# First cross attention of a Perceiver block: other dummies at the start, and two small matmuls moved behind the scores

### What does this kernel compute?

```python
Q_char = _linear(char_emb, Wq_c, bq_c)           # char_emb = layernorm(x), 4 x 32 x 128
K_sub  = _linear(subword_emb, Wk_s, bk_s)        # subword_emb = ctx, 4 x 512 x 128
V_sub  = _linear(subword_emb, Wv_s, bv_s)
scores = jnp.einsum('bqh,bkh->bqk', Q_char, K_sub) * scale
char2sub = jnp.einsum('bqk,bkh->bqh', jax.nn.softmax(scores, axis=-1), V_sub)
...
sub2char = ...                                    # the other direction, interpolated back to 32 tokens
gate = jax.nn.sigmoid(jnp.einsum('blh,oh->blo', jnp.concatenate([char2sub, sub2char], -1), Wg) + bg)
return gate * char2sub + (1 - gate) * sub2char    # and x = x + this
```

### What was edited?

Three short bfloat16 dummies are put between the dummies and the wait for the constants (`head_in`). The scores of batches 0 and 1 go ahead of the two matmuls of the query bias, which now stand in the loop, behind the wait for the second half of the context and ahead of batch 2. The matmul of the doubled residual goes behind the transposes of the first half of the probabilities. The one dummy ahead of the scores is dropped.

```diff
-FILL = dict(start=6, s0=1, x=4, y5=1, v3=1, s3=3, o3=2)
+FILL = dict(start=6, x=4, y5=1, v3=1, s3=3, o3=2)
...
             t.wait_ge(s["blank"], 1)
             fill(0, FILL["start"])
+            t.wait_ge(s["blank16"], 1)
+            for _ in range(3):
+                mm(PS[:, 0, 0:P], blank16[:], blank16[:])
             t.wait_ge(s["head_in"], 16)
...
             mix(B_BANK, for_all(bvd[:, 0:1]), ident, start=True)
-            mm(PS[:, 5, 2 * P:2 * P + 1], yT[:], mqk[:, P:P + 1], stop=False)
-            mm(PS[:, 5, 2 * P:2 * P + 1], for_all(cv(C_BQC)), cv(C_BKS), start=False).then_inc(s["qbk_mm"], 1)
-            t.wait_ge(s["bvd"], 3)
-            mix(B_BANK, ident, x0d[:])
-            fill(0, FILL["s0"])
             t.wait_ge(s["qpT"], 1)
             for b in range(B):
                 if b % 2 == 0:
                     t.wait_ge(s[f"ctxT{b // 2}_in"], 16)
+                if b == 2:
+                    mm(PS[:, 5, 2 * P:2 * P + 1], yT[:], mqk[:, P:P + 1], stop=False)
+                    mm(PS[:, 5, 2 * P:2 * P + 1], for_all(cv(C_BQC)), cv(C_BKS), start=False).then_inc(s["qbk_mm"], 1)
                 last = mm(PS[b * L:(b + 1) * L, 0, :], qpT[:, b * L:(b + 1) * L], ctxT[:, b * NCTX:(b + 1) * NCTX])
...
                 last.then_inc(s["p0_turned"], 1)
                 if h == 0:
                     gate(for_all(cv(C_BVS)), w0[:, W_GC])
+                    t.wait_ge(s["bvd"], 3)
+                    mix(B_BANK, ident, x0d[:])
```

### What does the profiler show before the change?

How to read it: one execution, slowest core, us unless ns; L and a number is a source line. 1 busy time by engine, 2 the same in 40 slices (tenths; PEclk the granted TensorE clock), 3 DMA queues, 4 the chain that set the end, 5 groups by cost and what they waited for, 6 DMA issues and landing times.

```text
span 108.2 us, 2606 instructions
## 1 busy us (share of the span) xinstructions
PE 100.4 (93%) x979; PEld 83.7 (77%) x979; DVE 68.3 (63%) x219; ACT 50.0 (46%) x134; POOL 13.6 (13%) x41
## 2 busy tenths in 40 slices
PE   6999899999999999999999896989898979999991
PEld 6792777788699999999998454555686758999990
DVE  0411646595674966657775679798986496585562
ACT  5120632448654643244673589595920440652210
POOL 2601004401040200002212210101003000200000
DMA  2899999999999920000000000000000000000000
GB/s 44 257 365 403 391 302 411 421 424 417 443 417 415 389 98 3 0 0 6 0 0 3 0 0 0 6 0 0 0 6 0 0 0 6 0 0 0 6 0 24
DMA packets 3339, 14.22 MB, mean 131 GB/s; under 512 B 504, under 2 KB 1152, under 8 KB 2432
## 3 DMA queue, kind: packets, MB, share of 16 engines
q1 hardware_dynamic: 3328, 14.06, 33.7%
HBM read 13.99 MB, written 0.07 MB: 130 GB/s over the span
## 4 chain that ended last, share of the span: by engine, by line
PE 71%; DVE 14%; DMA 6%; ACT 2%; issue 2%; SPq 2%; POOL 1%; DVEq 0%
PE PS L998 65%; DVE nmx L688 7%; DMA ctxT<-in_early 6%; PE PS L1314 3%; DVE ctxN L698 1%; PE PS L1179 1%; DVE ex L510 1%; ACT xe L943 1%; DVE mx L508 1%; DVE m L445 1%; POOL rs L345 1%; DVE ctxT L698 1%; ACT vb L861 1%; ACT e L879 1%; PE PS L1111 0%
## 5 line engine op out<-in xcount | busy, mean ns | idle before, releaser
L998 PE MATMUL PS<-yT,wab 128*128 128x128 f32 x120 | 14.8, 276 | 0.0
L936 ACT ACTIVATE sa<-PS,head 128x128 f32<-128x128 f32 x32 | 9.3, 367 | 11.0 <-PE PS L998 11.0
L998 PEld LDWEIGHTS PS<-yT,wab 128*128 128x128 f32 x120 | 14.0, 192 | 0.1
L943 ACT ACTIVATE xe<-PS,nmx 128x512 f32<-128x512 f32 x16 | 10.8, 686 | 4.2 <-DVE nmx L688 4.2
L1314 PEld LDWEIGHTS PS<-head,xe 128*128 128x128 f32 x64 | 6.7, 140 | 6.9 <-ACT xe L943 5.4
L1314 PE MATMUL PS<-head,xe 128*128 128x128 f32 x64 | 10.0, 283 | 2.1 <-ACT xe L943 1.0
L688 DVE TENSOR_REDUCE nmx<-PS 128x1 f32<-128x512 f32 x16 | 9.9, 684 | 2.3 <-PE PS L998 2.3
L616 DVE SCALAR_TENSOR_TENSOR hT<-PS,head,sa 128x128 f32<-128x128 f32 x28 | 8.0, 343 | 3.5 <-ACT sa L936 1.8
L998 PE MATMUL PS<-blank 128*128 128x128 f32 (+1 forms) x41 | 8.4, 339 | 1.0 <-POOL blank L332 1.0
L998 PE MATMUL PS<-wdn,hT 128*128 128x128 f32 x64 | 8.4, 277 | 0.0
L345 POOL TENSOR_TENSOR rs<-mv,half 128x1 f32<-128x1 f32 x7 | 4.0, 571 | 32.9 <-DVE mv L404 30.6
(11 more groups left out here) (250 smaller groups left out, 189.9 us busy)
## 6 DMA issues: line engine op xcount, KB each, us to landing
wab<-in_wab SPq DMA_DIRECT2D x4, 1024.0 KB, 16.0
wgu<-in_wgu SPq DMA_DIRECT2D x1, 2304.0 KB, 25.0
wdn<-in_wdn SPq DMA_DIRECT2D x4, 512.0 KB, 16.8
wdo<-in_wdo SPq DMA_DIRECT2D x1, 1152.0 KB, 27.3
ctxT<-in_early SPq DMA_DIRECT2D x2, 512.0 KB, 5.9
ctxN<-in_ctxN SPq DMA_DIRECT2D x1, 1024.0 KB, 9.1
w<-in_w SPq DMA_DIRECT2D x1, 512.0 KB, 9.4
w<-in_w SPq DMA_DIRECT2D x1, 384.0 KB, 7.0
```

The source lines that it names most:

```text
L936: a.activation(sa[:, n % 4], PS[:, ab_banks(e, f)[0], f * P:(f + 1) * P], ACT.Silu, bias=cv(C_B1A + n)).then_inc(s["sa"], 1)
L943: a.activation(xe[:, n % 3], PS[:, s_bank(n), :], ACT.Exp, bias=nmx[:, n:n + 1], accum_out=smx[:, n:n + 1]).then_inc(s["xe"], 1)
L998: return t.matmul(o, lhsT, rhs, start=start, stop=stop, skip_group_check=True)
```

### What were the times without the change?

| what | value |
|---|---|
| time, median of 3 runs (lowest to highest) | 109.74 us (109.08 to 110.32) |
| the profiled execution | 110.09 us, its span 108.2 us |
| TensorE matmul busy | 100.4 us, 93% of the span |
| VectorE / ScalarE / GpSimd busy | 68.3 / 50.0 / 13.6 us |
| granted clock of TensorE | 1.00 |
| chain that ended last | TensorE 71%, VectorE 14%, DMA 6% |

### Faster or slower?

Change in run time: +0.76%.

| | before | after |
|---|---|---|
| time, median of 15 runs each | 109.73 us | 110.58 us |
| lowest to highest | 109.04 to 111.11 us | 109.76 to 111.23 us |
| ratio, 95% interval | | 1.0076 (1.0053 to 1.0100) |
| the profiled execution, its span | 110.09 us, 108.2 us | 109.76 us, 107.8 us |

The change costs 0.8 us, 0.6 to 1.1 by the interval. The two profiled executions show the opposite, 0.4 us less of span. That is because the second half of the context landed 1 us earlier in the one after (8.17 instead of 9.16). Nothing in the change touches that transfer, which is issued at 2.56 us in both; with 109.76 us the execution is the lowest of its 15.

What follows compares the result with a forecast made beforehand. The prediction took the landing of the context's second half, not TensorE, as the bound. Terms 0 + 0.4 + 0.05 gave +0.45 us by the profile, taken as +0.3 for timed runs: 110.0 us, range 109.3 to 110.6.

Steps and rivals of the forecast that it cites:

- The kernel is bound by the landing of the second half of the context: Ahead of the scores of batches 2 and 3: a transfer landing at 9.15 us, not TensorE, sets the time.
- Taking the dummy and the residual off the queue ahead of the landing: On TensorE's queue before 9.15 us: dummy (0.39 us) and residual (0.47) ended before the landing, so gain on the chain 0.
- The bias pair behind the wait: Between the second half's landing and batch 2's scores: two query bias matmuls, formerly off the chain, now add 0.4 us.
- The residual between the two transposes: Ahead of the second pair of transposes: they go from 12.40 to about 12.7, pushing the context product by 0 to 0.1 us.
- The timed runs lose less than the profile shows: At the second half's landing: it may come before 9.15 us in timed runs, so +0.3 us is taken, not +0.45.
- The short dummies cost nothing: At TensorE's start, behind twelve passes ending at 3.91 us: a push of 0.2 to 0.3 us is swallowed, cost 0.
- The idle stretch of 0.7 us: Before 9.15 us: TensorE might fall to half rate, making some 1.7 us of matmuls take twice as long, 111.8 us.
- If the half lands at 8.3 or before: At the second half's landing: the way to a faster time, 0.3 us gained, 109.4 us.
- within 1%: Whole kernel: a time within 1% of the one before, chance 0.80; faster by over 1% had 0.08, slower 0.12.

### Why was the prediction right, and which terms it had wrong?

The main cause of the loss is where the two small matmuls of the query bias went. They were put into the loop behind the wait for the second half of the context, so they can start only when that half has landed, and the scores of batches 2 and 3, on which everything later hangs, wait for them. In the profile after the pair starts at 8.18 us and the scores at 8.71: 0.53 us. Moved there alone, they made the kernel slower by 0.65 us (ratio 1.0059, 1.0030 to 1.0089), of the whole change's 0.83 (1.0076); by the traces it is 0.53 of 0.67 us. With the pair just ahead of the wait and the rest of the change kept, the kernel took 110.23 instead of 110.58 us, a gain that is not clear of the noise. With three more pairs of the same shape, of zeros, in the same place the time rose by a further 1.4 us for 1.36 us of matmuls in the trace.

Point by point:

- **The kernel is bound by the landing of the second half of the context where the change acts.** Right for the profile that it was read from, but not for every execution. There is one profile each of the kernels before and after and of the six experiments. In seven the half landed between 8.6 and 9.6 us, in the kernel after at 8.17, and in only four of the eight did the chain run through this landing. In the kernel after and in the one with both moves taken back it ran through TensorE's own queue, in the one with the pair ahead of the wait through the landing of the first half, and in the one with the pair moved alone through matmuls at half pace. From batch 2's scores on, all that was seen downstream was constant: 5.45 to 5.46 us to the transpose of the attended context with the residual in its old place, 5.59 to 5.60 in its new one, and 93.5 us from there to the end in the kernels before and after. The next transfer is close, though: in the profile before, the context for the product landed at about 12.6, 0.2 us ahead of the copy that released the product. Whether it sets the time in some of the other executions is not shown.
- **Taking the dummy and the residual off the queue ahead of the landing gains nothing.** No run shows a gain: with the residual and the bias pair out of the later place and the dummy still missing, the kernel measured a ratio of 1.0021 (0.9996 to 1.0046), and with the residual alone moved 1.0043. Where the half lands early it is not quite nothing: the queue ahead of it is 0.83 us shorter (the first scores start at 7.12 instead of 7.95), and in the profile after, with the landing at 8.17, that let the second scores start at 8.71, where the old queue would have ended at about 9.0 (an estimate from the kernel before, 7.95 + 1.05).
- **The bias pair behind the wait costs 0.4 us.** The mechanism was right, the size too small: 0.53 us. The term had been taken from the starts of the pair and the matmul behind it among matmuls of 128 columns, 0.37 us. Between scores of 512 columns it is more, and that is not due to the wait: with the pair ahead of the wait, in a queue that never stood still, 0.53 us lie between its start and batch 2's scores as well (8.59 to 9.12). In the kernel with three more pairs the passes follow at 113 ns each (1.36 us for 12), though they compute one column. The Trainium skill, "TensorE: Matmul & The Clock Gate", section "LDWEIGHTS (loading the stationary operand)", prices a weight load by the columns of the stationary operand; by its formula 128 of them are 107 ns, an estimate. The trace agrees with it within 6 ns, if the load sets the spacing. Four passes of 113 ns are 0.45 us, and the other 0.08 lie in the change from and to the 512-column scores.
- **The residual between the two transposes costs 0 to 0.1 us.** Mis-sized: 0.13 to 0.15 us in all four profiles that have it. The start of the context product had been looked at, but not its second half: that waits for VectorE's second copy, which is pushed by the transposes (the copy idles 0.24 us, the weight loads 0.20). In time the residual alone measured +0.5 us, but between 0.07 and 0.9; whether it costs more than its 0.14 us stays open.
- **The timed runs lose less than the profile shows, as the half may land earlier: 0.45 became 0.3 us.** This is the step that failed. Its premise came true, as in five of the eight profiles the half landed before 9.0 us, but the measured loss, 0.6 to 1.1 us, is above both numbers. The sum by the traces without any discount is 0.53 + 0.14 = 0.67 us, near the low end of the interval, which leaves at most 0.1 us for a discount. Why none shows stays open: the executions without a profile have no landing on record.
- **The short dummies cost nothing.** Right: added alone they measured 1.0000 (0.9969 to 1.0032).
- **The idle stretch of 0.7 us might halve TensorE's pace (111.8 us).** It was not seen, but no profile has a stretch of that length ahead of the second half. The longest was 0.54 us, ahead of the first half in the kernel with the pair ahead of the wait: the scores of two batches behind it took 1.05 us, as everywhere, and the stages behind kept their lengths. None of the 15 times of the kernel after is above 111.23 us.
- **If the half lands at 8.3 or before, the change gains 0.3 us (109.4 us).** The profiled execution after is such a case, with the half at 8.17, and took 109.76 us. By the estimate above its second scores started 0.3 us earlier than the old queue would have let them, less the residual's 0.14; no measured time shows this gain.

The predicted 110.0 us lay 0.6 us under the 110.58 measured, and the loss of 0.8 us is more than twice the 0.3 us forecast. The range, up to 110.6, held it by 0.02 us, which is luck; "within 1%", which had the most weight, is what came (+0.76%).

One belief about the remedy fell as well. With the pair ahead of the wait but behind the scores of batches 0 and 1, and the residual still moved, the kernel still measured +0.5 us. There the first half landed at 7.47 and the second at 8.86, and the two batches and the pair need 1.52 us: about 0.2 us of the pair stay on the chain, beside the residual's 0.14. In its old place, ahead of the first scores, the pair was hidden in the profile before: TensorE was through with batches 0 and 1 at about 9.00 and still had to wait for the landing at 9.16.

### What carries over to other kernels?

Look on which side of a wait a moved instruction comes to stand: in an in-order queue anything between a wait and the work it guards is added to the chain at full price, however small its output. Put side work ahead of a wait where the queue has room, and compare the room between two landings with all that is queued between them, not with the side work alone. And when a transfer's landing varies by more than the effect, measure stages from the landing and from the guarded work, not by the spans of two profiles.

### What did the runs show that was not expected?

- A matmul of one column is not cheap in float32: with 128 x 128 weights each of its two passes took 113 ns, as the passes of full 128-column matmuls do that follow each other at 0.22 us per matmul.
- The landing of the second half varies from 8.2 to 9.6 us over the eight profiles, one execution of each kernel, with the same issue times (2.56 us): 1.4 us, beside 2.1 us between the lowest and the highest time of the kernel before.
- When TensorE's passes come up to full pace varies too. In the profile of the kernel with the bias pair moved alone the constants landed at 4.06 us, TensorE stood idle for 0.20 us before them, and float32 matmuls followed each other at 0.43 us up to 9.5 us, twice the later 0.22:

```profile
4.11 0.80 PE L998 MATMUL PS<-head 128*128 128x129 f32 x2 [0.20 <-DMA head<-in_early]
...
6.52 0.64 PE L998 MATMUL PS<-head,pair 128*128 128x128 f32 x2
6.95 0.64 PE L998 MATMUL PS<-head 128*128 128x128 f32 x2
...
9.08 0.63 PE L998 MATMUL PS<-blank 128*128 128x128 f32 x2
9.64 1.05 PE L998 MATMUL PS<-ctxT,qpT 128*32 128x512 f32 x4
```

  Its scores began at 9.64 instead of 7.95 in the kernel before, and the execution took 111.94 us. Half the pace reads as the lower of the clock's two levels, 1.2 instead of 2.4 GHz, but the granted clock in the windows of the same profile reads 1.00 (window, us, busy of each engine, granted clock, DMA share, GB/s):

```profile
6.00:9.00 3.00, 3.00 (x16) 3.00 (x15) 0.29 (x1) 0.56 (x2) 0.00 (x0) 1.00 0.96 325
```

  In the kernel with the short dummies alone the passes were at full pace from 4.35. Whether the short dummies prevent the late rise is not shown: with them it came between about 4 and 6 us in five profiles, without them at about 4.9, 6.5 and 9.5 in three.
